# Eight of the 32 rows of the eighth head's sums made by ScalarE instead of GpSimd, with ScalarE's work for the next tile moved behind its second sigmoid

### Which function is being tuned?

```python
sim = jnp.einsum('pbnhd,hkpd->pbnhk', q, keys_p)
scores, idx = jax.lax.top_k(sim, K)
all_scores = (scores[0][..., :, None] + scores[1][..., None, :]).reshape(b, s, NH, K * K)
all_idx = (idx[0][..., :, None] * NK + idx[1][..., None, :]).reshape(b, s, NH, K * K)
sc, pk = jax.lax.top_k(all_scores, K)
indices = jnp.take_along_axis(all_idx, pk, axis=-1)
wd = down[indices]
hmid = jnp.einsum('bnd,bnhkd->bnhk', inputs, wd)
hmid = jax.nn.sigmoid(sc) * jax.nn.gelu(hmid, approximate=False)
wu = up[indices]
return jnp.einsum('bnhk,bnhkd->bnd', hmid, wu)
```

### What was edited?

GpSimd makes 24 rows of the eighth head's sums in place of 32. ScalarE makes the other eight, each as an Identity of 32 similarities with one similarity as its bias. It does that behind its second sigmoid of the same tile, and the eighth sigmoid waits for it. The copy of the similarities and the two Gelus, which came behind the eighth sigmoid, now come behind the second sigmoid of the next tile, ahead of the eight rows.

```diff
+        PROWS = NK - 8
...
                 for h in range(PH):
                     pool.wait_ge(S("tc"), t * PH + (h + 1))
-                    pool.tensor_tensor(Z[:, h].rearrange("p (i j) -> p i j", i=NK),
-                                       sim[:, q % 2, h, 0, :].unsqueeze(2).to_broadcast([P, NK, NK]),
-                                       sim[:, q % 2, h, 1, :].unsqueeze(1).to_broadcast([P, NK, NK]),
+                    n = NK if h < PH - 1 else PROWS
+                    pool.tensor_tensor(Z[:, h].rearrange("p (i j) -> p i j", i=NK)[:, 0:n],
+                                       sim[:, q % 2, h, 0, 0:n].unsqueeze(2).to_broadcast([P, n, NK]),
+                                       sim[:, q % 2, h, 1, :].unsqueeze(1).to_broadcast([P, n, NK]),
                                        ALU.add).then_inc(S("z_pool"), 1)
...
+            def next_operands(b, q, r):
+
+                if exists(b, q, 2):
+                    scores_in(*following(*following(b, q, r)))
+                if not final(b):
+                    if q == 0 and not (isinstance(b, int) and b == 0):
+                        act.wait_ge(S("wt_done"), 2 * TPB * b + 1)
+                    hidden_in(b + 1, 1 - r, (2 * q, 2 * q + 1))
+
+            def last_rows(b, q):
+
+                t = b * TPB + q
+                act.wait_ge(S("tc"), (t + 1) * PH)
+                act.wait_ge(S("sm_ready"), t + 2)
+                act.sem_inc(S("mark"), 1)
+                for i in range(PROWS, NK):
+                    op = act.activation(Z[:, PH - 1, i * NK:(i + 1) * NK], sim[:, q % 2, PH - 1, 1, :], ACT.Identity,
+                                        bias=sim[:, q % 2, PH - 1, 0, i:i + 1])
+                op.then_inc(S("z_act"), 1)
+
             def tile(b, q, r, where):
                 t = b * TPB + q
                 for h in range(PH):
                     act.wait_ge(S("z_pool"), t * PH + (h + 2))
                     act.wait_ge(S("mk_done"), t * PH + (h + 1))
+                    if h == PH - 1:
+                        act.wait_ge(S("z_act"), t + 1)
                     act.activation(SG[:, h % RING, :], Z[:, h, :], ACT.Sigmoid).then_inc(S("sg_done"), 1)
+                    if h == 1 and where != "first":
+                        next_operands(*preceding(b, q, r))
+                    if h == 1:
+                        last_rows(b, q)
                     if h == 3 and where != "first":
                         output(*preceding(b, q, r))
                     if h == 5 and q == 1 and not final(b):
                         bn_apply(b + 1, 1 - r)
-                if exists(b, q, 2):
-                    scores_in(*following(*following(b, q, r)))
-                if not final(b):
-                    if q == 0 and where != "first":
-                        act.wait_ge(S("wt_done"), 2 * TPB * b + 1)
-                    hidden_in(b + 1, 1 - r, (2 * q, 2 * q + 1))
```

### Where does the old version spend its time?

One profiled execution on the slowest core, in us unless ns is written; L12 is line 12 of the kernel. 1 busy time (PEld: TensorE's weight loads), 2 busy tenths in 40 slices (PEclk: granted clock), 3 DMA queues, 4 the chain that ended last, 5 costly groups with the idle time before them and its releaser, 6 DMA issues.

```text
span 1414.4 us, 21874 instructions
## 1 busy us (share of the span) xinstructions
PE 1146.4 (81%) x6730; PEld 900.7 (64%) x6730; DVE 1172.3 (83%) x2318; ACT 840.5 (59%) x1236; POOL 727.0 (51%) x472
## 2 busy tenths in 40 slices
PE   3989988877999999878667887878888778888773
PEld 1446557766899999445454664656676666666563
DVE  5299997799699999777754555999899999999995
ACT  2486774334444444566525455888787777877743
POOL 0046655201000000777510005999999999999994
PEclk9998896689999999998669998999999999999976
DMA  8003233747645552111210000000000000000002
GB/s 260 4 25 73 66 84 77 214 120 218 160 122 134 127 123 54 46 47 44 78 37 1 1 0 0 2 1 1 2 0 0 0 2 0 0 0 1 1 1 60
DMA packets 176396, 77.26 MB, mean 55 GB/s; under 512 B 111389, under 2 KB 166566, under 8 KB 175910
## 3 DMA queue, kind: packets, MB, share of 16 engines
q1 hardware_dynamic: 171802, 65.39, 18.1%
q0 software_dynamic: 4496, 10.76, 2.6%
HBM read 49.04 MB, written 27.07 MB: 54 GB/s over the span
## 4 chain that ended last, share of the span: by engine, by line
PE 31%; DVE 28%; issue 15%; POOL 13%; ACT 6%; DMA 2%; SPq 1%; DVEq 1%; POOLq 0%; ACTq 0%
DVE RF L1854 9%; POOL RW L439 7%; DVE RW L786 5%; PE bank L551 4%; POOL xs_d L959 3%; PE bank L538 3%; ACT bank L658 3%; PE bank L1167 2%; PE bank L1177 2%; PE bank L1276 2%; POOL RP L967 2%; DVE RP L760 2%; PE bank L481 2%; DMA RH<-xs_d 2%; PE bank L1078 2%
## 5 line engine op out<-in xcount | busy, mean ns | idle before, releaser
L439 POOL TENSOR_TENSOR RW<-RW 128x1024 f32<-128x1024 f32 x256 | 494.1, 1969 | 171.4 <-ACT RW L640 143.0
L786 DVE SCALAR_TENSOR_TENSOR RW<-RW,RP,bank 128x1024 f32<-128x1024 f32 x256 | 313.5, 1277 | 34.4 <-ACT bank L658 34.2
L658 ACT ACTIVATE bank<-RW 128x1024 f32<-128x1024 f32 x256 | 259.7, 1025 | 52.8 <-DVE RW L786 32.6
L551 PEld LDWEIGHTS bank<-con,RW 128*128 128x128 f32 x2048 | 238.0, 146 | 66.9 <-DVE RW L786 36.9
L551 PE MATMUL bank<-con,RW 128*128 128x128 f32 x2048 | 265.3, 282 | 16.5 <-DVE RW L786 11.4
L994 POOL DMA_INDIRECT RK<-ys_d,slot x64 | 70.2, 1096 | 236.9 <-DMA ys_d<-RH 212.6
L1854 DVE SCALAR_TENSOR_TENSOR RF<-RV,small,RF 128x512 f32<-128x512 f32 x208 | 156.1, 751 | 6.3
L538 PE MATMUL bank<-RK 128*128 128x128 f32 x512 | 86.7, 339 | 90.9 <-DVE RK L776 90.9
L538 PEld LDWEIGHTS bank<-RK 128*128 128x128 f32 x512 | 79.8, 245 | 114.9 <-issue 83.2
L1474 ACT ACTIVATE RH<-bank,eb 128x256 f32<-128x256 f32 x156 | 63.6, 472 | 42.4 <-PE bank L1167 29.4
L1167 PE MATMUL bank<-RH,RW 128*128 128x256 f32 x312 | 84.3, 418 | 0.0
(11 more groups left out here) (262 smaller groups left out, 2190.5 us busy)
## 6 DMA issues: line engine op xcount, KB each, us to landing
RW<-in_w SPq DMA_DIRECT2D x78, 256.0 KB, 3.1
xs_d<-RS SPq DMA_DIRECT2D x1, 4992.0 KB, 17.7
RH<-xs_d SPq DMA_DIRECT2D x39, 128.0 KB, 3.1
ys_d<-RH SPq DMA_DIRECT2D x39, 128.0 KB, 3.0
klv_d<-RA SPq DMA_DIRECT2D x8, 512.0 KB, 6.6
RH<-klv_d SPq DMA_DIRECT2D x16, 256.0 KB, 3.6
RA<-in_x SPq DMA_DIRECT2D x4, 512.0 KB, 6.1
klv_d<-RT SPq DMA_DIRECT2D x8, 256.0 KB, 3.5
```

The lines of the kernel that those rows point to most:

```text
L439: pool.tensor_tensor(Z[:, h].rearrange("p (i j) -> p i j", i=NK), sim[:, q % 2, h, 0, :].unsqueeze(2).to_broadcast([P, NK, NK]), sim[:, q ...
L551: mm = pe.matmul(pb[2 + e // 4][:, (e % 4) * P:(e % 4 + 1) * P], Z[:, h, e * P:(e + 1) * P], ident, start=(h == 0 and e % 4 == 0), stop=(h ...
L658: act.activation(SG[:, h % RING, :], Z[:, h, :], ACT.Sigmoid).then_inc(S("sg_done"), 1)
L786: dve.scalar_tensor_tensor(Z[:, h, :], Z[:, h, :], t8[:, q % 2, h, 7:8], SG[:, h % RING, :], ALU.is_ge, ALU.mult).then_inc(S("mk_done"), 1)
```

### How fast was the old version?

| | |
|---|---|
| median of three runs | 1416.71 us |
| profiled execution | 1416.21 us, span 1414.4 us |
| L439 GpSimd, sums of one head, x256 | 1969 ns each |
| L658 ScalarE, sigmoid of one head, x256 | 1025 ns each |
| L786 VectorE, mask of one head, x256 | 1277 ns each |
| L760 VectorE, sums for the thresholds, x32 | 1675 ns each |
| table load of ScalarE | 1283 ns each |

### What was predicted before the run?

A ring of waits through all engines was taken to bound the tile loop: 2.46 us off, 2.0 to 2.4 us of rows on, about 0.4 us less a tile, 13 us over some 30 tiles: 1404 us, 8 in 10 between 1391 and 1417.

### What happened to the run time?

Slower: a run takes 1.7% more time than it did.

The changed kernel took 1441.44 us, the median of four runs (1437.94 to 1445.21), against 1416.76 us before: a ratio of 1.017, 95% interval 1.0145 to 1.0195. It is slower by 25 us where 13 us less was forecast.

The account below looks back on a forecast made before the run.

Parts of the forecast that it names:

- the overlap: First two sigmoids run while VectorE looks for thresholds; load and third sigmoid fit within two masks of 1.23 us, saving 2.46 us.
- the ring: Cycle of waits through all engines, one tile long, said to limit the tile loop: 15.8 to 16.2 us after the change.
- The eight rows: On ScalarE between second Gelu and table load: about 0.3 us each, 0.25 us apart, adding 2.0 to 2.4 us a tile.
- The forecast of the slower side: Rows of 0.35 us each, 2.8 us in all, make a tile 0.3 us longer: about 1426 us; chance of slower 0.11.
- TensorE's last matmul and the second Gelu: At a tile's end the matmul releases the Gelu, which ends at 1229.74; load, sigmoid and next first mask (1232.12) follow.
- the chain: The waits through all engines that the prediction took to set the tile time, 15.8 to 16.2 us after the change.
- GpSimd's share: In each tile GpSimd sheds a quarter of 1.97 us, 0.5 us, and at 15.3 us no longer limits.
- VectorE's floor of 15.5 us a tile: VectorE's own work in the tile loop, claimed to keep a tile from taking less than 15.5 us.

### Why was the prediction wrong?

**The main cause.** The change moved ScalarE's table load from ahead of a tile's first sigmoid, which waits for no mask of its own tile, to ahead of the third. Sigmoids and masks share a ring of two buffers, and the third sigmoid must wait for the first mask to free its buffer. The load, 1.28 us, and the sigmoid, 1.03 us, then follow the first mask one after the other, against one mask of VectorE, and VectorE idles 1.24 us ahead of the third mask in nearly every tile, 35.8 us in all where it idled none. The first masks did stop waiting for the Gelu, as forecast, but that gave back only 15.8 us (30.6 to 14.8). VectorE's idle time ahead of its masks grew by 19.3 us, and its sums for the thresholds grew by 9.4 us; the span grew by 27.5. With one extra sigmoid of a single column, which has the table loaded ahead of that wait, the changed kernel took 1408.66 us in place of 1441.44. With the order alone, all rows left to GpSimd, it took 1441.42 us.

**The step that failed** was the overlap that the prediction counted on: "The load and the third sigmoid must then be done for the third mask, two masks of 1.23 us later: 2.46 us come off the ring." That took the load as free to start behind the Gelu and the rows, as in the trace of before, where it started 0.02 us behind the Gelu, and it gave load and sigmoid two masks of time where they had one. In a tile of the changed kernel (1219 to 1223 us) it started 0.06 us behind the end of the first mask, after 1.95 us of idle time of ScalarE. The ring of two buffers makes sigmoid k wait for mask k-2; for the first two sigmoids those are masks of the tile before, for the third it is the first mask of its own tile. The Trainium skill, page "ScalarE: Activation LUTs", section "Step-by-step: what each stage is for", says that the compiler places a table load right before the activation that needs it. The trace agrees: in that tile the load ends 0.02 us ahead of the third sigmoid, and it stood behind that sigmoid's wait.

**The eight rows** were put on that ring with 2.0 to 2.4 us. Eight took 1.79 us, 0.313 us each with starts 0.21 us apart ((1.79 - 0.313) / 7). In the changed kernel they lay off the path, in ScalarE's wait. The forecast of the slower side, rows of 0.35 us each and 1426 us, had the direction and not the cause. With the load early they do lie on the path: 1408.66 us with them on ScalarE, 1396.06 us with all rows on GpSimd. The Trainium skill, page "ScalarE: Activation LUTs", section "What ACT_TABLE_LOAD costs", gives an activation with a pointer as bias about 280 ns and 0.833 ns a column, and an overlap of about 93 ns between neighbours; by that an estimate for 32 columns is 307 ns, 214 ns apart. The trace agrees, with 313 and 211 ns.

**TensorE's last matmul and the second Gelu** set when the load and the first sigmoid could run before, and the prediction kept them in the chain. In the changed kernel both Gelus run back to back (1.09 us for two), and hardly wait for TensorE inside the loop: they come two sigmoids later, when the matmuls are done.

**GpSimd's share**, half a microsecond a tile, was right in size and beside the point. Its eighth head fell to 1.47 us, but its idle time behind TensorE rose from 28.2 to 69.7 us, since VectorE's stall set the pace. (The 15.3 us a tile that the prediction left it counts eight sums of 1.97 us end to end; in the kernel before, GpSimd worked 16.3 less 0.85, or 15.4 us a tile, so 14.9 would be left. No conclusion hangs on it.) With the load early and nothing taken off it, GpSimd idled 9.3 us for TensorE and the kernel was the fastest of all, 1396.06 us.

**VectorE's floor of 15.5 us a tile** took its sums for the thresholds at their mean of before. That mean went from 1675 to 1968 ns, 9.4 us over 32 tiles, with nothing in these instructions changed, and to 1537 ns when the load alone was moved forward. A sum ends 0.55 us after the sum of GpSimd that is running when it starts, so its length depends on the moment at which it starts. The prediction has no term for this, and about a third of VectorE's added time (9.4 of 28.7 us) came that way.

### What carries over to other kernels?

An instruction that the compiler puts ahead of another, such as a table load, takes on the place of that other among the waits. When work that switches tables is moved, look at what the next activation there must wait for. If that comes late, run a tiny activation of the same function ahead of the wait, so that the table is loaded there. A gap of an engine can hide moved work without gain, so measure the order and the moved work apart: here the order alone cost about 25 us, its repair gave 45, and the moved rows took 13 of that back.

### What did the runs show of the hardware?

VectorE's sums for the thresholds (512 columns, both inputs and the output in SBUF) took from 0.74 to 2.44 us in the same loop of the kernel before. Two of them, each between the two sums of GpSimd that it meets (start us, us):

```profile
1210.80 1.92 POOL L439 TENSOR_TENSOR RW<-RW 128x1024 f32<-128x1024 f32 x1
1210.84 2.42 DVE L760 TENSOR_TENSOR RP<-RP 128x512 f32<-128x512 f32 x1
1212.66 2.37 POOL L439 TENSOR_TENSOR RW<-RW 128x1024 f32<-128x1024 f32 x1
...
1225.82 1.91 POOL L439 TENSOR_TENSOR RW<-RW 128x1024 f32<-128x1024 f32 x1
1227.33 0.95 DVE L760 TENSOR_TENSOR RP<-RP 128x512 f32<-128x512 f32 x1
1227.69 2.36 POOL L439 TENSOR_TENSOR RW<-RW 128x1024 f32<-128x1024 f32 x1
```

The first starts 0.04 us into a sum of GpSimd, the second 1.51 us into one; both end about 0.55 us after it. The sum of GpSimd that follows takes 2.37 and 2.36 us in place of 1.91. So it is in all 192 sums of the six kernels that ran: VectorE's ended 0.55 to 0.62 us after GpSimd's (after the next one's, where it had started within 0.05 us of the end of one), and the sum of GpSimd that followed took 2.35 to 2.43 us, where the 1248 other sums of a full head took 1.90 to 1.93. The Trainium skill, page "SBUF — State Buffer", section "🔬 SBUF: two separate sides", says that a VectorE instruction with two inputs in SBUF and a GpSimd instruction that reads SBUF lock each other out for a whole instruction. The traces agree, with these numbers.

So the mean of VectorE's sums follows the moment at which they start beside GpSimd's, and not the length of a tile. It was 1968 and 1982 ns in the two kernels whose load waits, and 1537 and 1557 ns in the two with the new order and an early load. But it was 1698 ns with the eight rows in the old order, though a tile there is as long as in the changed kernel (17.4 us on average in both, from 900 to 1360 us). No run moved that moment alone, and how each kernel comes to its own stays open.
